# A graph layer and a routed FFN on one core: the left-over nodes' neighbours are told from PE's matrix alone, and the order of the work is chosen anew

## What was changed

PE's matrix for the turn ORDERED is now `raised`, with ones above the diagonal and 200 on it, where `before` has ones above and -200 on it. The product is then at least 200 exactly where the node is a neighbour, so one comparison, with `ABOVE` (400) added to `least`, takes the place of the scoring pass over `left_adj` and of its product with the comparison. The tables of turns, engines and positions are new. `before` stays in use for the ranks.

```diff
+ABOVE = 2 * (NONE - 1)
 TURNS = [
-    (0, 3), (0, 1), (1, 3), (6, 1), (1, 1), (2, 2), (2, 1), (5, 2), (0, 2), (0, 5), (4, 2), (3, 1), (7, 2),
-    ORDERED, (1, 2), (0, 4), (4, 1), (3, 2), (5, 1), (3, 3), (7, 1), (0, 6), (2, 3), (1, 4), (6, 2), LEFT]
+    (0, 1), (2, 2), (0, 2), (1, 1), (2, 1), (0, 3), (6, 1), (1, 3), (5, 2), (1, 2), (7, 2), (3, 2), (4, 2),
+    ORDERED, (2, 3), (4, 1), (3, 1), (0, 4), (7, 1), (5, 1), (0, 6), (1, 4), (3, 3), (0, 5), (6, 2), LEFT]
-TURN_POS = [1, 2, 3, 4, 5, 7, 9, 10, 15, 16, 20, 21, 22, 23, 26, 27, 28, 29, 30, 35, 36, 39, 40, 41, 42, 43]
+TURN_POS = [1, 2, 3, 4, 5, 7, 8, 9, 11, 16, 17, 18, 22, 23, 24, 27, 28, 30, 31, 33, 36, 38, 39, 40, 42, 43]
-ACT_HOT = [2, 4, 5, 6, 7, 8, 16, 18, 19, 21, 23, 24]
+ACT_HOT = [0, 2, 4, 5, 6, 7, 8, 15, 16, 19, 22]
-POOL_HOT = [3, 9, 10, 12, 15, 25]
+POOL_HOT = [3, 9, 10, 14, 17, 25]
...
-    TOP_AT = [[6, 7, 8, 10, 14, 16, 16, 17], [10, 11, 11, 12, 13, 13, 15, 24]]
+    TOP_AT = [[4, 6, 6, 16, 18, 19, 20, 21], [10, 10, 11, 14, 14, 17, 18, 24]]
-    OUT_AT = [38, 40]
-    Y_AT = [37, 41]
+    OUT_AT = [39, 39]
+    Y_AT = [39, 41]
-    LEFT_ADJ_AT = 9
+    LEFT_ADJ_AT = 14
-    LEFT_SCORE_AT = 21
-    SETUP_AT = 10
-    FIRST_AT = 20
-    RANK_DVE = [8, 10, 16, 17, 17, 18, 19, 20]
-    MASK_PE = [1, 4, 4, 4, 5, 6, 8]
+    SETUP_AT = 19
+    FIRST_AT = 28
+    RANK_DVE = [10, 14, 17, 18, 19, 25, 25, 28]
+    MASK_PE = [6, 7, 7, 8, 8, 12, 13]
...
+            pool.affine_select(out=raised[:, :], in_=earlier[:, :], compare_op=ALU.not_equal, fill=float(NONE - 1),
+                               base=0, pattern=[[1, P]], channel_multiplier=-1).then_inc(s_const, 1)
...
-                        mm = pe.matmul(slot_ps[n % 2][:, jt * P:(jt + 1) * P], left_at[:, jt, :], before[:, :],
+                        mm = pe.matmul(slot_ps[n % 2][:, jt * P:(jt + 1) * P], left_at[:, jt, :], raised[:, :],
...
-                dve.wait_ge(s_leftscore, b + 1)
+                if b > 0:
+                    dve.wait_ge(s_h0T, 2 * b)
...
-                                                   scalar=least[:, jt:jt + 1], in1=part, op0=ALU.is_gt, op1=ALU.mult)
+                                                   scalar=least[:, jt:jt + 1], in1=down[:, jt * P:(jt + 1) * P], op0=ALU.is_gt, op1=ALU.mult)
...
-                    dve.tensor_copy(least[:, :], small[:, 3 * TT + 2:3 * TT + 2 + NG])
+                    dve.tensor_scalar(least[:, :], small[:, 3 * TT + 2:3 * TT + 2 + NG], float(ABOVE), None, ALU.add)
...
-                if p == LEFT_SCORE_AT:
-                    dve.wait_ge(s_leftadj, 16 * (b + 1))
-                    if b > 0:
-                        dve.wait_ge(s_h0T, 2 * b)
-                    dve.scalar_tensor_tensor(out=left_score[:, :], in0=left_adj[:, :], scalar=0.0, in1=down[:, :],
-                                             op0=ALU.not_equal, op1=ALU.mult).then_inc(s_leftscore, 1)
```

More of the change, by code:

```diff
@@ L93, in gnn_ffn_program @@
     CAP_RUNS = [(g, t, CAPS[g][t]) for g in range(NG) for t in range(TT) if t == 0 or CAPS[g][t] != CAPS[g][t - 1]]
-    CONSTS = 12
+    CONSTS = 13
     assert HUBS == 1 and NG == IT and len(TURN_POS) == NT
@@ L113, in gnn_ffn_program @@
[L113 to L118, removed]
+    MASK_AT = [[0, 0, 1, 1, 6, 6, 6], [0, 0, 1, 4, 5, 6, 10]]
+    STATS_AT = [27, 29, 36, 39]
+    NORM_AT = [0, 6]
+    STD_AT = [1, 6]
+    NEWTON_AT = [2, 6]
+    XN_AT = [[7, 10, 10, 10], [7, 8, 11, 11]]
+    HI_AT = [20, 22]
+    RANK_PE = [[15, 22, 23, 26, 28, 28, 31, 31], [18, 21, 23, 24, 29, 31, 35, 36]]
+    RANK_ACT = [[11, 13, 22, 23, 24, 24, 31, 43], [18, 21, 24, 27, 29, 31, 34, 39]]
@@ L119, in gnn_ffn_program @@
+    TOP_AT = [[4, 6, 6, 16, 18, 19, 20, 21], [10, 10, 11, 14, 14, 17, 18, 24]]
+    ROWS_AT = [28, 31]
+    ADJ_NEXT_AT = [3, 26]
+    REDUCE_AT = [[10, 12, 42, 42], [19, 29, 33, 36]]
+    SUM_AT = [3, 5]
+    SUM_STATS_AT = [4, 6]
+    H0_AT = [7, 10]
     XT_PE = 0
-    XT_ACT = 2
+    XT_ACT = 1
     HUBT_PE = 1
[L122 to L128, removed]
@@ L129, in gnn_ffn_program @@
-    LAYER_ACT = [[17, 19, 22, 24, 24, 25, 25, 25], [27, 30, 30, 30, 32, 33, 35, 36]]
-    OUT_AT = [38, 40]
-    Y_AT = [37, 41]
+    HUBT_ACT = 1
+    GNN_AT = [2, 4, 4, 6]
+    TURN_PE = [10, 11]
+    TURN_ACT = [10, 11]
+    W_PE = [15, 15, 15, 16]
+    W_ACT = [11, 11, 12, 14]
+    LAYER_PE = [[17, 17, 21, 22, 22, 24, 25, 26], [27, 29, 29, 31, 33, 33, 36, 36]]
+    LAYER_ACT = [[18, 18, 22, 22, 26, 27, 27, 27], [27, 29, 29, 30, 33, 34, 36, 38]]
+    OUT_AT = [39, 39]
+    Y_AT = [39, 41]
     VERDICT_AT = 41
@@ L133, in gnn_ffn_program @@
     SPLIT_AT = 25
-    GATHER_AT = [[16, 25, 25, 27, 32, 32, 32, 32, 36, 43, 43, 46, 46, 51, 51, 54, 54, 57, 57, 58, 58, 59, 59, 62,
-        62], [35, 35, 38, 38, 38, 39, 43, 45, 45, 47, 50, 51, 52, 52, 54, 54, 58, 62, 63, 65, 68, 69, 69, 70, 73]]
-    FIRST_W_AT = 2
+    GATHER_AT = [[22, 22, 26, 27, 29, 34, 34, 34, 36, 45, 46, 46, 47, 51, 52, 55, 57, 58, 58, 59, 59, 60, 60, 60,
+        66], [35, 35, 38, 39, 40, 41, 44, 45, 46, 46, 46, 51, 51, 51, 51, 53, 55, 60, 61, 64, 65, 67, 67, 70, 70]]
@@ L137, in gnn_ffn_program @@
+    FIRST_W_AT = 5
     TOTALS_AT = 36
-    COUNT_AT = 43
-    SUM_TOTALS_AT = 2
-    FLAG_AT = 2
+    COUNT_AT = 42
+    SUM_TOTALS_AT = 1
+    FLAG_AT = 1
     NUMBER_AT = 3
     LIST_AT = 3
-    FIND_AT = 7
-    FOUND_AT = 8
-    LEFT_ADJ_AT = 9
+    FIND_AT = 6
+    FOUND_AT = 7
+    LEFT_ADJ_AT = 14
     LEFT_MASK_AT = 16
-    LEFT_SCORE_AT = 21
-    LEFT_TURN_AT = 16
-    LEFT_GATHER_AT = [30, 30, 31, 31, 31, 33]
+    LEFT_TURN_AT = 15
+    LEFT_GATHER_AT = [29, 32, 33, 33, 34, 35]
     LEFT_MAX_AT = 37
-    LEFT_HI_AT = 41
@@ L152, in gnn_ffn_program @@
[L152 to L155, removed]
-    SETUP_AT = 10
-    FIRST_AT = 20
-    RANK_DVE = [8, 10, 16, 17, 17, 18, 19, 20]
-    MASK_PE = [1, 4, 4, 4, 5, 6, 8]
-    MASK_COPY = [2, 2, 3, 5, 5, 6, 7]
+    LEFT_HI_AT = 39
+    LEFT_LO_AT = 41
+    ROUTE_AT = 33
+    PICK_AT = 38
+    ZERO_AT = 14
+    SETUP_AT = 19
+    FIRST_AT = 28
+    RANK_DVE = [10, 14, 17, 18, 19, 25, 25, 28]
+    MASK_PE = [6, 7, 7, 8, 8, 12, 13]
+    MASK_COPY = [2, 2, 3, 4, 4, 5, 5]
@@ L191, in gnn_ffn_program @@
         onesb = sb("onesb", [P, P], BF16)
+        raised = sb("raised", [P, P], BF16)
         down = sb("down", [P, N], F16)
@@ L373, in gnn_ffn_program @@
         s_leftmask = sem("s_leftmask")
-        s_leftscore = sem("s_leftscore")
         s_leftturn = sem("s_leftturn")
@@ L682, in left_rows @@
                     pool.wait_ge(s_leftmask, b)
-                    pool.wait_ge(s_leftscore, b)
                 pool.indirect_dma_start(left_adj[:, :], None, adj_rows,
```

## What the kernel has to compute

```python
x = x + gnn(adj, layernorm(x), W, b)
x = x + ffn(layernorm(x), route_id, Wi, bi, Wr, br, Ws, bs, Wo, bo)

def gnn(A, X, W, b):
    mask = A != 0
    vals, idx = top_k(where(mask, -arange(N), -inf), 25)     # the first 25 neighbours
    feats = where((vals > -inf)[..., None], X[idx], -inf)
    agg = feats.max(axis=2)
    agg = where((mask.sum(-1) <= 25)[..., None], maximum(agg, 0), agg)
    return relu(concat([X, agg], -1) @ W + b)

def ffn(x, ...):                                            # 64 tiles of 128 tokens
    h = relu(x @ Wi.T + bi)
    for l in range(2):
        h = relu(h @ Ws[l] + bs[l] + h @ Wr[l, e].T + br[l, e] + h)
    return h @ Wo.T + bo
```

## Baseline

| | |
|---|---|
| median of 3 runs | 655.15 us (654.21 to 659.42) |
| profiled execution | 655.97 us |
| its span | 654.2 us |
| PE busy | 511.7 us (78%) |
| DVE busy | 543.4 us (83%) |
| ACT busy | 417.9 us (64%) |
| POOL busy | 426.3 us (65%) |
| chain that ended last | DVE 40%, PE 35%, issue 11%, ACT 4%, DMA 3% |

### Profiler output for the unedited kernel

One profiled execution on the slowest core, in us unless ns is written; L12 is line 12 of the kernel. 1 busy time (PEld: TensorE's weight loads), 2 busy tenths in 40 slices (PEclk: granted clock), 3 DMA queues, 4 the chain that ended last, 5 costly groups with the idle time before them and its releaser, 6 DMA issues.

```text
span 654.2 us, 10799 instructions
## 1 busy us (share of the span) xinstructions
PE 511.7 (78%) x3091; PEld 409.4 (63%) x3092; DVE 543.4 (83%) x1023; ACT 417.9 (64%) x825; POOL 426.3 (65%) x381
## 2 busy tenths in 40 slices
PE   3546366686799679969896799788987899799692
PEld 2235255464588459857785598557964798498491
DVE  3888888888999998999999989998999989588401
ACT  5535323377679766978697758785878585554360
POOL 4476564368868885878788858785888678862000
PEclk9997777787999899998998989988997899799797
DMA  9669999679978977897879677968695564275041
GB/s 311 240 191 192 324 336 378 202 214 300 266 239 211 234 223 229 208 241 201 299 203 257 188 250 207 254 173 276 183 288 117 163 170 110 65 212 175 1 130 39
DMA packets 144585, 139.01 MB, mean 212 GB/s; under 512 B 69851, under 2 KB 109956, under 8 KB 144516
## 3 DMA queue, kind: packets, MB, share of 16 engines
q1 hardware_dynamic: 129220, 105.95, 58.6%
q0 software_dynamic: 9984, 23.09, 12.6%
q10 hardware_dynamic: 5312, 9.18, 4.2%
HBM read 105.29 MB, written 17.83 MB: 188 GB/s over the span
## 4 chain that ended last, share of the span: by engine, by line
DVE 40%; PE 35%; issue 11%; ACT 4%; DMA 3%; DVEq 3%; POOL 1%; ACTq 0%; POOLq 0%
PE ffn_ps L1042 13%; DVE acc L1210 11%; PE slot_ps L954 10%; DVE top L1334 5%; DVE score L1336 4%; PE ffn_ps L1051 4%; DVE onehot L1197 4%; DMA at<-mask 2%; PE prep_ps L1070 2%; PE ffn_ps L1027 2%; DVE h L1220 2%; DVE score L1326 1%; DVE stats L1457 1%; DVE x L1450 1%; PE ffn_ps L1132 1%
## 5 line engine op out<-in xcount | busy, mean ns | idle before, releaser
L659 POOL DMA_INDIRECT gath<-feature_table,idx x200 | 215.3, 1077 | 61.5 <-issue 50.8
L954 PE MATMUL slot_ps<-onehot,xsplit 128*128 128x512 f32 (+1 forms) x704 | 201.8, 414 | 28.1 <-DVE acc L1210 27.3
L1210 DVE TENSOR_TENSOR acc<-slot_ps,acc 128x896 f32<-128x896 f32 (+5 forms) x184 | 175.4, 965 | 19.6 <-PE slot_ps L954 18.5
L954 PEld LDWEIGHTS slot_ps<-onehot,xsplit 128*128 128x128 f32 x704 | 127.7, 204 | 60.6 <-issue 36.7
L1042 PEld LDWEIGHTS ffn_ps<-hT,wst 128*128 128x128 f32 x1024 | 132.0, 199 | 10.6 <-issue 6.3
L1042 PE MATMUL ffn_ps<-hT,wst 128*128 128x128 f32 x1024 | 135.7, 285 | 0.1
L781 ACT ACTIVATE hT<-ffn_ps,tile_bias 128x128 f32<-128x128 f32 x256 | 80.0, 367 | 63.2 <-PE ffn_ps L1042 62.6
L675 POOL TENSOR_SCALAR onehot<-rank,ranks 128x896 fp32r<-128x896 bf16 (+1 forms) x40 | 94.2, 2355 | 14.0 <-PE slot_ps L954 12.9
L792 ACT ACTIVATE rank<-prep_ps 128x448 bf16<-128x448 f32 x120 | 59.4, 549 | 39.6 <-PE prep_ps L1070 30.4
L694 POOL DMA_INDIRECT xnT<-feature_table,left_idx x48 | 48.9, 1018 | 47.4 <-DVE left_idx L1227 34.3
L875 ACT ACTIVATE mask<-adj_sb 128x1024 bf16<-128x1024 uint32 x56 | 58.2, 1047 | 23.7 <-DVE wst L1441 11.8
(11 more groups left out here) (172 smaller groups left out, 778.0 us busy)
## 6 DMA issues: line engine op xcount, KB each, us to landing
adj_sb<-in_adj_dram SPq DMA_DIRECT2D x64, 512.0 KB, 5.5
wst<-folded_weights SPq DMA_DIRECT2D x128, 256.0 KB, 3.4
folded_weights<-wst ACTq DMA_DIRECT2D x34, 256.0 KB, 5.6
hT<-in_L_ffn_Wr_dram SPq DMA_DIRECT2D x26, 256.0 KB, 6.7
xs<-in_x_dram SPq DMA_DIRECT2D x8, 512.0 KB, 3.9
feature_table<-xn SPq DMA_DIRECT2D x8, 512.0 KB, 3.6
x<-in_x_dram SPq DMA_DIRECT2D x8, 512.0 KB
out_dram<-h SPq DMA_DIRECT2D x16, 256.0 KB, 4.2
```

Of the source, the lines that this page charges most:

```text
L659: pool.indirect_dma_start(gath[:, j, :], None, tables[b], bass.IndirectOffsetOnAxis(ap=idx[:, b % 2, 0, j:j + 1], axis=0)).then_inc(signal ...
L954: mm = pe.matmul(slot_ps[n % 2][:, c0:c1], rows, onehot[:, unit(n), c0:c1], start=(part == 0), stop=(part == PARTS - 1))
L1210: dve.tensor_tensor(acc[:, f % 2, 0:cols], slot_ps[n % 2][:, 0:cols], acc[:, f % 2, 0:cols], ALU.max).then_inc(s_max, 1)
```

## Timing with the edit

Change in run time: -5.8%.

The changed kernel takes 617.53 us (median, 617.11 to 618.56) where the kernel before takes 654.68 us beside it: a ratio of 0.9425, 95% interval 0.9373 to 0.9476. Ratios and intervals here compare executions in the chip's faster state alone, while medians are of all executions.

A forecast was written before the change was run, and what follows sets the result against it. VectorE (DVE) was taken to bound the middle stages; 1.4 + 0.5 = 1.9 to 2 us less DVE work a stage, counted as 1.5 us over eight stages, gave 655 - 12 = 643 us, 8 times in 10 between 634 and 653.

The forecast's parts named there:

- The price of a one-hot: On DVE, seven one-hots cost 7.25 us a stage before; five full ones at 1.12 us and three narrow ones about 6.7.
- The value of the removed pass: DVE's scoring pass over left_adj goes: 11.5 us in eight passes, 1.44 us each; its work joins an existing comparison.
- DVE bounds the middle stages: Middle stages take 66.1 to 66.2 us, with DVE busy for 61.4 to 62.5 us and PE for 57 to 58.
- The new order as a small term: A better order may return some of DVE's 4 to 5 us of idle a stage.
- The risk it named: New turns and places make DVE wait more on PE and ACT, 2.5 us a stage against 1.9 saved; then 660 us.
- The start: The first stage sets up PE's inputs later in program order, which may lose as much as a better order returns.

## Afterwards

### Why the prediction was right on the side and wrong on the size

**What the gain was.** Of 37 us, 17 to 18 came from one meeting of two instructions in most stages: DVE's one-hot of turn 14 ran beside GpSimd's split of the features and took 3.35 us instead of 0.68, in five of eight stages, and PE waited 2.5 us for the fold behind it. With GpSimd's split shortened and nothing else moved, the old order without the pass went from 653.2 to 635.5 us; the same shortening in the changed kernel, where the two do not meet, gave 617.0 against 617.5 us. Another 4 to 7 us were the one-hot of turn 11, 1.84 us beside a GpSimd one-hot: with it moved by two turns as well, 628.8 us. In the changed kernel no one-hot takes more than 0.91 us. The removed pass was worth 3 to 4 us: with it gone and all tables old, 653.2 us against 656.5 us. So the forecast was right on the side, but what it counted on gave about a tenth of the gain; that the new tables also ended these meetings was luck for it.

**The price of a one-hot.** The prediction reckoned a full DVE one-hot at 1.12 us, the group's mean, and so found 7.25 us a stage before and 6.7 after. This is the step that failed. The median was 0.68 us and the longest 3.35; a mean of 1.12 between them is two populations. DVE's 58.0 us on one-hots became 37.7 us, 2.5 us a stage, where the forecast had half a microsecond. And that half was not there either: by the medians the seven one-hots of before cost 4.6 us a stage and the eight of after 4.5 (the narrow ones 0.28, 0.35 and 0.48 us, as estimated). Nearly all of the 2.5 us was stretch. PE's wait of 2.5 us for the fold behind the stretched one-hot had no term at all. The first maximum over the gathered rows told the same: 11.8 us for eight before, 7.6 after, with a shortest one of 0.94 us in both.

The Trainium skill, in "GPSIMD Engine Reference", section "8. Key points", says that GpSimd shares its SBUF interfaces with VectorE and contends with DVE instructions in a 2-port mode or with two SBUF inputs. A kernel that only measured DVE operations beside GpSimd one-hots agrees for two SBUF inputs: SBUF maximum 959 to 1192 ns on average, masking product 1226 to 1555 ns, but fold from PSUM and MAX8 unchanged. The one-hot, with one SBUF tensor input, went from 688 to 1373 ns; whether it runs in a 2-port mode no run shows.

**The value of the removed pass.** The prediction counted 11.5 us of it on DVE and most of that on the path. DVE did lose 8.9 us of busy time when the pass alone went, but the steady stage went only from 66.1 to 65.4 us. The pass stood right behind the stretched one-hot and its folds, where PE was late; without it DVE waited for PE there, 0.76 and 1.63 us in one stage. Of five stages with the long meeting four kept their length within 0.4 us without the pass, and one that lacked it went from 64.9 to 62.9 us. With the new tables and the pass put back, 620.0 us against 617.5: it was not dearer in the new order.

**DVE bounds the middle stages.** Right, with a rider. Four extra one-hots in front of the middle folds of each stage of the changed kernel, 2.8 us of busy time, cost 28 us in all, 3.5 us a stage. But DVE's time has a price by its place. With the stretched one-hot put behind the fold instead of before it, it still took 2.37 us, and the kernel took 637.2 instead of 653.2 us.

**The new order as a small term.** The prediction allowed it to give back some of 4 to 5 us of DVE's idle a stage. That idle hardly moved (66.1 less 61.4 and 66.2 less 62.5 before, 61.0 less 57.1 and 62.0 less 57.7 after). The order made DVE's instructions shorter instead, which a sum of fixed durations can't show. The risk it named, turns and places that make the engines wait, is real: the new turns on the old positions took 687.3 us, with DVE busy for only 508.0 us; the old turns on the new positions took 645.1 us.

**The start.** The set-up's later positions were held a possible loss. With the old first stage in the changed kernel the time was 616.3 against 618.6 us on one chip, intervals overlapping: about 2 us lost by the medians, which is not settled.

**What stays open.** From 628.8 us (old tables without the pass, both stretched one-hots mended) to the changed kernel's 617.5 some 11 us are not taken apart. The profiles show 0.5 us a stage, and a first merge that came at 135.5 to 138.1 us in two profiles of the changed kernel against 140.4. How much of that is narrower one-hots, gather maxima that no longer meet GpSimd, or the fit of turns and positions, no run tells. The shares above were measured in the old order; no edit of the changed kernel brought a costly meeting back. Making DVE's one-hot of turn 18 a turn earlier there gave an overlap with the split in six stages, and neither a longer one-hot nor a longer kernel (615.8 us).

### What to carry to other kernels

When a group's mean lies far from its median, price the work at the median and look up what ran beside the long ones; DVE instructions with two SBUF inputs, or one-hots from SBUF to SBUF, may be held up by a GpSimd tensor instruction, at some phases to its very end and at others not at all. Before removing work, look at what the engine does next: if it will wait there for a partner that is late for another reason, mend that reason first. And a long instruction that can't be avoided belongs behind the operation that the partner waits for, not before it.

### What the runs showed of the hardware

- The phase decides what a meeting costs, and not simply who starts first. In the kernel before, DVE's full one-hot took 1.84 us where it began 0.33 us before GpSimd's (2.55 us), and 1.25 us where it began 0.26 us after it; both ended 1.04 us before GpSimd's end. Begun 1.1 us after GpSimd's it took 0.68 us, as if alone (old tables, turn 11 two turns later). Begun 1.5 us after, it took 1.50 us and ended 0.48 us after GpSimd's end (changed kernel, old turns).
- GpSimd's subtraction of two SBUF tiles (2.38 us) held DVE's one-hot to the very end, whether DVE's began 0.48 us before it (3.35 us in all) or 0.52 us after it (2.37 us): both ended 0.49 us after it. Begun 0.19 us before it, DVE's took 0.68 us and the subtraction 2.72 us.
- In one steady stage of the kernel before, both one-hots took 0.68 us, and between its merges that stage lasted 64.9 us where its neighbours on either side lasted 68.1 us, although the scoring pass met the split there and took 3.03 us instead of 1.21. The effect is regular but hangs on phase, so a change elsewhere can switch it on or off.
